# Products on TensorE that nothing reads, ahead of four stages; a branch ahead of its wait; the first up weights rounded by VectorE

## The diff under test

Ahead of the first transposes TensorE runs five products of constants. It runs 18 products of the first up weights ahead of up (0,0), 10 ahead of up (1,2) of the second network, and 8 ahead of gate (2,2). Nothing reads what they write. In the up layers the wait for xn moves behind the branch, into both of its arms. The first up weights are rounded by VectorE, behind its first reduction, in place of ScalarE.

```diff
--- before.py
+++ after.py
@@ -580,9 +580,6 @@
                 if kind == "in":
                     e.wait_ge(S["pe_a"], a + 1)
                     e.activation(tile(x_t, i), bank[:, :], ACT.Copy).then_inc(S["act_a"], 1)
-                    if s == ("in", 0, 1):
-                        e.wait_ge(S["ld_up"], 32)
-                        e.activation(w_f[0][:, 0:1024], w_in[0][:, 0:1024], ACT.Copy).then_inc(S["up_round"], 1)
                 elif kind == "gsum":
                     r = slice(64 * i, 64 * i + 64)
                     e.wait_ge(S["pe_a"], a + 1)
@@ -770,6 +767,7 @@
             def up(s, low):
                 kind, f, i = s
                 x = xn_f[f][:, i % 2]
+                e.wait_ge(S["dve_xn"], VAR_AT[("var", f, i)] + 1)
                 for m in range(KT):
                     for bank, o, done in ((take_a(A_AT[s] + m)[:, :], 0, "pe_a"), (take_d(D_AT[s] + m), 512, "pe_d")):
                         r = slice(o + 128 * m, o + 128 * m + 128)
@@ -829,6 +827,8 @@
                              ).then_inc(S["pe_d"], 1)
 
             e.wait_ge(S["consts"], 1)
+            for _ in range(5):
+                e.matmul(take_a(0)[:, 0:128], cent_w[:, :], mean_w[:, :], start=True, stop=True)
             for s in STEPS:
                 kind, f, i = s
                 if s in INNER:
@@ -857,7 +857,12 @@
                 elif kind == "up":
                     if i == 0:
                         e.wait_ge(S["w2_round" if f else "up_round"], 1)
-                    e.wait_ge(S["dve_xn"], VAR_AT[("var", f, i)] + 1)
+                    if s == ("up", 0, 0):
+                        for _ in range(18):
+                            e.matmul(take_a(a)[:, :], w_f[0][:, 0:128], w_f[0][:, 0:512], start=True, stop=True)
+                    if s == ("up", 1, 2):
+                        for _ in range(10):
+                            e.matmul(take_a(a)[:, :], w_f[1][:, 0:128], w_f[1][:, 0:512], start=True, stop=True)
                     if_low("up", up, s)
                 elif kind in ("hid1", "hid2"):
                     if s == ("hid1", 0, 0):
@@ -970,6 +975,10 @@
                                             aqs[g][r, b, n], start=True, stop=True)
                     last.then_inc(S["pe_d"], 1)
                 elif kind == "gate":
+                    if i == 2:
+                        for _ in range(8):
+                            e.matmul(take_a(a)[:, :].rearrange("p (b t) -> p b t", b=2), gate_x[:, 0, 0:128],
+                                     xnp[:, 0, 0:2, PAD:PAD + L], start=True, stop=True)
                     e.wait_ge(S["st_turned"], i // 2 + 1)
                     for m in range(2):
                         c = slice(128 * m, 128 * m + 128)
@@ -1237,6 +1246,8 @@
                     e.wait_ge(S[("ld_up", "ld_h1", "ld_hid")[i]], (32, 16, 32)[i])
                     e.tensor_reduce(low_max[:, i:i + 1], low_halves(lo, hi), AX_X, ALU.max,
                                     apply_absolute_value=True).then_inc(S["low_seen"], 1)
+                    if i == 0:
+                        e.tensor_copy(w_f[0][:, 0:1024], w_in[0][:, 0:1024]).then_inc(S["up_round"], 1)
                     if i == 2:
                         e.tensor_copy(w_f[0][:, 3072:5632], w_in[0][:, 3072:5632]).then_inc(S["hid_round"], 1)
                 elif kind in ("hid1", "hid2"):
```

## What the kernel has to compute

```python
def ffn(x):                                        # 128 -> 512 -> 512 -> 512 -> 128, ternary weights, scaled per row
    h = silu(lin(x, w1_w, w1_s)) * lin(x, w2_w, w2_s)          # "up"
    h = gelu(lin(h, h1_w, h1_s))                               # "hid1"
    h = gelu(lin(h, h2_w, h2_s))                               # "hid2"
    return lin(h, w3_w, w3_s)                                  # "down"

x = x + 0.5 * ffn(layernorm(x))
x = x + attention(layernorm(x))    # conv + silu, delta rule in chunks of 32, three FIR filters,
                                   # a gate: gelu([hs, stats] @ gW1 + gb1) @ gW2, softmax over 5 paths, RMS norm, Wo
x = x + 0.5 * ffn(layernorm(x))
```

## Where the time went without the edit

| what | before |
|---|---|
| median of 3 runs | 422.59 us (421.84 to 423.66) |
| the profiled execution, its own time | 424.87 us |
| its span in the profile | 423.1 us |
| TensorE matmul busy | 359.7 us (85%) |
| VectorE busy | 303.1 us (72%) |
| ScalarE busy | 274.2 us (65%) |
| GpSimd busy | 54.2 us (13%) |
| mean granted TensorE clock | 0.905 of full |
| chain that ended last | TensorE 62%, VectorE 25%, issue 5%, ScalarE 5%, DMA 2% |

### Its profile

How to read it: one execution, slowest core, us unless ns; L and a number is a source line. 1 busy time by engine, 2 the same in 40 slices (tenths; PEclk the granted TensorE clock), 3 DMA queues, 4 the chain that set the end, 5 groups by cost and what they waited for, 6 DMA issues and landing times.

```text
span 423.1 us, 9751 instructions
## 1 busy us (share of the span) xinstructions
PE 359.7 (85%) x4096; PEld 268.1 (63%) x4096; DVE 303.1 (72%) x479; ACT 274.2 (65%) x431; POOL 54.2 (13%) x115
## 2 busy tenths in 40 slices
PE   5499999999999999897679479566599994969996
PEld 3277786667866776886567365433267763558885
DVE  1897578736648858999567967867858899597433
ACT  4779875879879886383332254416678843687873
POOL 5000000000012241103888100000000000000000
PEclk9799999999999998699757689685999999889999
DMA  8900005500000000254030000800000000001001
GB/s 265 339 2 1 3 1 183 167 3 2 1 2 0 1 3 3 61 167 115 5 115 3 3 3 3 274 2 2 0 2 2 2 2 1 0 2 48 7 2 50
DMA packets 14469, 19.49 MB, mean 46 GB/s; under 512 B 1104, under 2 KB 9296, under 8 KB 14416
## 3 DMA queue, kind: packets, MB, share of 16 engines
q1 hardware_dynamic: 14128, 18.68, 13.9%
q10 hardware_dynamic: 288, 0.02, 0.0%
HBM read 17.65 MB, written 1.05 MB: 44 GB/s over the span
## 4 chain that ended last, share of the span: by engine, by line
PE 62%; DVE 25%; issue 5%; ACT 5%; DMA 2%; SPq 0%; DVEq 0%; ACTq 0%
PE ps_a L767 13%; PE ps_a L768 13%; PE ps_a L890 4%; PE ps_d L767 3%; PE ps_d L768 3%; DVE arena L1161 3%; PE ps_a L957 3%; PE ps_a L947 2%; DVE arena L1158 2%; PE ps_a L935 2%; PE ps_a L980 2%; PE ps_d L957 2%; PE ps_a L978 2%; DMA w_in<-in_h 2%; PE ps_a L987 2%
## 5 line engine op out<-in xcount | busy, mean ns | idle before, releaser
L767 PE MATMUL ps_a<-acts,w_f 128*128 128x512 f32 x256 | 102.3, 400 | 3.2 <-ACT acts L637 2.1
L768 PE MATMUL ps_a<-acts,w_f 128*128 128x512 f32 x256 | 99.8, 390 | 0.0
L767 PEld LDWEIGHTS ps_a<-acts,w_f 128*128 128x128 f32 x256 | 48.0, 188 | 17.3 <-ACT acts L637 3.6
L768 PEld LDWEIGHTS ps_a<-acts,w_f 128*128 128x128 f32 x256 | 48.1, 188 | 10.3 <-issue 0.7
L637 ACT ACTIVATE acts<-ps_a,vec 128x512 fp32r<-128x512 f32 x64 | 44.5, 696 | 0.0
L1246 DVE TENSOR_TENSOR acts<-ghbuf,acts 128x512 fp32r<-128x512 f32 x32 | 21.2, 688 | 20.8 <-ACT acts L637 20.8
L1246 DVE TENSOR_TENSOR acts<-gbuf,acts 128x512 fp32r<-128x512 f32 x32 | 21.5, 687 | 17.5 <-ACT acts L637 17.4
L634 ACT ACTIVATE gbuf<-ps_a,vec 128x512 f32<-128x512 f32 x32 | 22.2, 695 | 14.1 <-DVE acts L1246 8.4
L890 PE MATMUL ps_a<-xnp,conv_w 128*128 128x512 f32 x108 | 27.3, 407 | 0.0
L634 ACT ACTIVATE ghbuf<-ps_a,vec 128x512 f32<-128x512 f32 x32 | 22.4, 699 | 7.1 <-PE ps_a L768 7.0
L935 PE MATMUL ps_a<-toep,arena 96*32 96x96 f32 x512 | 24.2, 356 | 0.0
(11 more groups left out here) (221 smaller groups left out, 794.4 us busy)
## 6 DMA issues: line engine op xcount, KB each, us to landing
toep<-in_fir SPq DMA_DIRECT2D x24, 288.0 KB, 5.1
w_in<-in_h SPq DMA_DIRECT2D x4, 1024.0 KB, 8.1
g_rows<-in_gW SPq DMA_DIRECT2D x4, 640.0 KB, 5.8
w_in<-in_w SPq DMA_DIRECT2D x6, 256.0 KB, 4.3
iobuf<-in_x SPq DMA_DIRECT2D x4, 256.0 KB, 6.2
y<-iobuf SPq DMA_DIRECT2D x3, 256.0 KB, 2.2
toep<-in_taps SPq DMA_DIRECT2D x1, 512.0 KB, 5.0
toep<-in_proj SPq DMA_DIRECT2D x1, 256.0 KB, 8.2
```

The costliest lines, as they stand in the source:

```text
L767: e.matmul(bank, w, hi, start=start, stop=False)
L768: return e.matmul(bank, w, lo, start=False, stop=stop)
```

## Timing with the edit

The kernel needs nearly the same time, 0.46% less.

| | before | after |
|---|---|---|
| median of 22 runs each, on the same chips | 422.25 us | 420.65 us (418.62 to 421.92) |
| ratio of after to before | | 0.9954, 95% interval 0.9939 to 0.9970 |
| the profiled execution, its own time | 424.87 us | 420.39 us |
| its span | 423.1 us | 418.7 us |
| TensorE matmul busy | 359.7 us | 365.6 us |

The change makes the kernel 0.46% faster, 1.9 us by the ratio (0.0046 x 422.25; by its interval 1.3 to 2.6 us). The two medians lie 1.6 us apart.

The account below looks back on a forecast made before the run. The prediction took VectorE to hold the kernel at the start, then TensorE to limit the first network. Its terms, 1.6 + 0.7 + 0.3 = 2.6 us, took 422.59 to 420.0 us, within 417.8 to 422.4.

Parts of the forecast that it names:

- a gain over 0.5%: Whole kernel: faster by over 0.5%, chance 0.56; within 0.5% had 0.38, slower 0.06.
- The forecast's way to a slower kernel: First up layer: 18 products at 0.427 us each end at 19.0, delay it 2 to 3 us; about 425 us, slower 0.06.
- The first layer, 1.6 us: First up layer: TensorE stays at full level, the branch overlaps the products; 1.4 us of VectorE idleness returns, 1.6 with what follows.
- VectorE's idle time bounds the gain: First up layer: VectorE's second normalization ends near 18.8 whatever TensorE does, so only its idle time, 1.4 us, comes back.
- The five small products and the rounding, nothing: Kernel start: rounding on VectorE fits ahead of the 10.30 us reduction, which waits for its load; both give nothing.
- The gates of tiles 2 and 3, 0.7 us: Ahead of the gates: eight products fill 1.8 us, leave 2.8 idle; clock under an even chance to hold, 0.7 us.
- The 10 products ahead of up (1,2) of the second network, 0.3 us: Up (1,2): VectorE already busy 3.00 of 3.10 us; faster products and the earlier branch give perhaps 0.3 us.
- TensorE is the limit in this network, and the gain stays: After the first up layer: TensorE limits the first network, so the 1.6 us gained there stays.

## Afterwards

### Why the prediction was right in its time, and which of its steps failed

**The main cause.** In the first up layer of the kernel before, VectorE was kept waiting by TensorE, twice, for 0.43 and 0.94 us: TensorE began 1.42 us after its input (the normalized tile, xn) was whole and then ran at the half level (0.50 granted). Taking away either the late start or the half level takes away nearly all of that wait. Counted from the start of the first normalization, the first hidden product starts after 15.72 us before, 14.17 after, 14.17 with nothing but the wait moved behind the branch (the early branch), 14.16 with everything but the early branch, and 14.42 with the whole change but the 18 products cut to almost nothing. The early branch alone gave a ratio of 0.9958 (0.9929 to 0.9987), the whole change 0.9954 (0.9939 to 0.9970): no difference between the two is measured, so the gain can be had by moving one wait. Everything but the early branch gave 0.9974 (0.9947 to 1.0001). That all of the 1.9 us arise in the first layer is not shown: each kernel has one trace, and these differ further on by more than the change is worth.

**The time.** Forecast was 420.0 us, within 417.8 to 422.4, as a sum of 2.6 us; measured were 420.65 us and 1.9 us by the ratio. The likelier of the forecast's outcomes, a gain over 0.5%, narrowly did not come: it was 0.46%. The forecast's way to a slower kernel, 18 products at the half level, did not come either: they took 4.65 us, near the 4.1 foreseen. That the time came out so near is in part luck, as the terms below show.

**The first layer, 1.6 us.** The size held: 1.55 us (15.72 - 14.17). That VectorE's idle time bounds the gain, however fast TensorE is, held too: VectorE goes from its second normalization to the products without a gap. What the prediction did not separate is the carrier. It took the clock to be the gain and the branch to be something that overlaps. With the clock at 0.50 in the first up layer, 1.30 of the 1.55 us remain.

**The five small products and the rounding, nothing.** The prediction held that they give nothing, as VectorE waits for the load of the hidden weights. That is not shown false for the trace of before, where this reduction was the last wait. No run takes out either of the two alone. But that wait is a near tie. In the kernel with the early branch alone the four mean matmuls took 3.78 us, against 2.02 with the five products ahead of them, and VectorE stood 0.93 us waiting for ScalarE behind them. The change can be worth up to that much in such an execution. It is the five products that quicken the means: these matmuls took 1.99 to 2.34 us in the four traces with the five products, 2.80 before, 3.10 with 28 tiny matmuls added to the kernel before, and 3.78 again with 110 tiny matmuls in place of the five products. The kernels with the rounding on ScalarE began the reduction of the hidden weights at 9.60, 10.10 and 10.30 us, the five with it on VectorE at 9.34 to 9.51. Why the load landed earlier is open; it makes 0.93 us of the 2.49 us by which the trace of after leads at the first hidden layer.

**The gates of tiles 2 and 3, 0.7 us: this is the step that failed.** The prediction gave the clock an under even chance to hold behind 8 products and 2.8 us of idleness, and booked 0.7 us for it. The clock fell in all four traces with 8 products (0.60 in the 3 us from the first gate product of after): from the last layer norm ahead of the gates to the first up layer of the second network, up (1,0), the lead over before changed by 0.03 us at most, so the term was 0. The local price was about right: 19 products instead of 8 held the clock and brought 1.47 us by up (1,0) (from the first gate product to there it took 5.92 us and not 7.54). But 0.80 of them were lost again at the output products of the last two tiles, and some 0.7 us reached the end; a held clock here was worth half of what the prediction priced it at. Leaving the gates out makes the sum 1.9 us, the measured gain, but that is luck: its 0.3 us for up (1,2) did not come, and it holds neither the earlier load nor the loss in the attention.

**The 10 products ahead of up (1,2) of the second network, 0.3 us.** It was 0. The lead over before grows from 4.41 to 5.00 us at the first product of this layer, and the layer runs at the full level, but at the last product of the kernel the lead is 4.40 again. VectorE was the limit there: before, it was busy for 3.00 of 3.10 us of this layer while the clock was 0.51.

**What the prediction left out.** "TensorE is the limit in this network, and the gain stays" is true to the end of that network (lead 2.49 to 2.50 us). Then the 28 pairs of weight load and matmul that the change puts at the front of TensorE's instruction stream move a stop (idle time for which the profile shows no wait) into the 256 small gram products of the attention. From the first gram product to the first token transpose it takes 20.49 us before and 22.51 after, and 21.93 with 28 pairs of tiny products as the only edit; with the early branch alone 20.74, and with the stream moved by 128 pairs 20.47. So the shift costs here 1.1 to 2.0 us in the five traces that have it. From there to the recurrence product at 222.59 us the time falls from 46.90 us to 45.58 in after, so 0.70 us of the 2.02 stay lost; but it is 45.10 with the stream moved by 128 pairs, with its stops at the places of before, so this second part is not shown to be the shift's. The five traces with a shift of 28 pairs lie between 0.70 lost and 1.48 won over both stretches, and the net price in an average execution stays open.

**What the traces show beyond that is not shown to be the change's.** Some 1.6 us of the 4.4 between the spans come from the gates of tiles 0 and 1, 9.63 us before and 8.00 after, where the clock was 0.66 in one (250 to 255 us) and 1.00 in the other. The kernel with the early branch alone, which has no added product, took 7.99 us there; that with 28 tiny pairs added to the kernel before took 9.73, and that with the stream moved by 128 pairs 9.33. The other three took 8.00 to 8.09. With one execution of each, chance and cause can't be told apart.

### What to carry to other kernels

Before filling a gap with unread products, look at who waits behind it: here one moved wait took the same VectorE idle time as 18 products did, and the two did not add up. What remains of the gap decided here whether filler kept the clock: 8 products that left 2.79 us lost it, 10 that left 0.77 us and 19 that left 0.39 us held it. Follow such a gain to the last product: the 19 won 1.47 us, and about half of it was gone by the end, and the 10 won nothing in a layer that VectorE paced. And each filler moves everything behind it in the instruction stream: 28 pairs cost 1.1 to 2.0 us in one stretch. So after such an edit look for gaps put down to "issue" in stretches of short products, and compare at which product they fall.

### What the runs showed of the hardware

- TensorE stops at places fixed in its instruction stream, which repeat after 256 instructions or a whole part of that. 28 pairs of weight load and matmul more put a stop behind 232 gram products (1.4 to 1.9 us long) instead of behind 256 and four transposes (0.28 us), and 128 pairs more put it back there (0.24 us). The stops that show lie 254 to 507 matmuls apart, near multiples of 127.
- A conditional branch behind a wait costs, the first time in this kernel, 1.42 us from the end of the wait to the first product, and 0.67 us in a later layer (xn at 373.21, product at 373.88); with the wait behind the branch it is 0.06 us in both. The Trainium skill, "Runtime: NRT & Kernel Launch", section "Instruction fetch mechanics", says that a taken branch out of the fetched stretch has to wait for a fetch; the 1.42 us here also hold the reading of the flag, and no run parts the two.
- The granted clock in the first microseconds does not tell how fast TensorE runs: it reads 1.00 while the same four matmuls of the first layer norm took 3.78 us with the early branch alone, 2.80 before and 2.02 after. No run shows whether the record is wrong or something other than the clock slowed them. The Trainium skill, "TensorE: Matmul & The Clock Gate", section "Seeing it yourself", warns that recorded clock events can be unreliable; these three traces would fit that at their start.
- Matmuls of 32x32 weights and 64 columns that all use the same corner of the array and write the same place are not short: at the start of the kernel 28 took 3.19 us and 110 took 11.93, 0.11 us each, and at 10.78 us 18 of them took 1.19 us, 0.066 each. The gram products, of the same shape but spread over the array and the bank, took 3.47 us for 256, 0.014 us each. No run parts the corner from the shared output.
